# A convolution-attention hybrid on eight cores: seven of eight output blocks shared between engines, and one power per half in the last norm

### What does this kernel compute?

```python
t = t + linear_attn(_ln_t(t), ...)        # gives t_tok below
t = t + ffn(_ln_t(t), weight, bias)

def _ln_t(v, eps=1e-5):
    m = mean(v, -1); s = var(v, -1)
    return (v - m) / sqrt(s + eps)

def ffn(x, weight, bias):                 # value of the straight-through form
    w = sign(weight - mean(weight)) * mean(abs(weight))
    y = x @ w + bias
    return round(clip(y, -1, 1) * 7) / 7
```

### What was edited?

The constant F_SHARED, the number of blocks that ScalarE and GpSimd help to finish, goes from 6 to 7. In the second norm of layer 1 GpSimd issues one power of 4 columns per half in place of two of 2 columns, and z_scale waits for one signal per half.

```diff
-F_SHARED = 6
+F_SHARED = 7
...
             for hf in range(HF):
-                for i in range(4 * hf, 4 * hf + 4, 2):
-                    power(az[:, i:i + 2], vz[:, i:i + 2], z_pow_in, hf + 1, z_pow)
+                power(az[:, 4 * hf:4 * hf + 4], vz[:, 4 * hf:4 * hf + 4], z_pow_in, hf + 1, z_pow)
             for tt in range(F_SHARED):
                 pool.wait_ge(f2_ok, tt + 1)
...
             def z_scale(hf):
-                dve.wait_ge(z_pow, 2 * hf + 2)
+                dve.wait_ge(z_pow, hf + 1)
```

### What does the profiler show before the change?

How to read it: one execution, slowest core, us unless ns; L and a number is a source line. 1 busy time by engine, 2 the same in 40 slices (tenths; PEclk the granted TensorE clock), 3 DMA queues, 4 the chain that set the end, 5 groups by cost and what they waited for, 6 DMA issues and landing times.

```text
span 355.1 us, 7000 instructions; the slowest of 8 cores (353.2 to 355.1 us)
## 1 busy us (share of the span) xinstructions
PE 322.8 (91%) x2947; PEld 179.8 (51%) x2947; DVE 243.3 (69%) x381; ACT 216.6 (61%) x266; POOL 194.8 (55%) x105
## 2 busy tenths in 40 slices
PE   0189999999799999999999999898899999999992
PEld 0134444444266666666666677443555445455540
DVE  1698667765766767666666597227877456898896
ACT  1190564666889999999999999034766222412271
POOL 2169955910499999999999987100510000203153
PEclk9999999999999999999999999999899999999998
DMA  7993395200003031230301010000000000000014
GB/s 163 290 339 119 74 334 126 61 0 1 0 2 90 16 79 44 48 75 18 86 9 31 5 29 2 2 0 0 2 0 3 0 1 2 0 2 0 2 77 159
DMA packets 8303, 20.34 MB, mean 57 GB/s; under 512 B 1616, under 2 KB 2000, under 8 KB 7632
## 3 DMA queue, kind: packets, MB, share of 16 engines
q1 hardware_dynamic: 8272, 19.90, 19.8%
HBM read 11.49 MB, written 2.10 MB: 38 GB/s over the span
## 4 chain that ended last, share of the span: by engine, by line
PE 69%; DVE 10%; issue 8%; POOL 7%; DMA 3%; ACT 2%; SPq 0%; POOLq 0%; DVEq 0%; ACTq 0%
PE PS L318 10%; PE PS L320 10%; PE PS L319 10%; PE PS L413 6%; PE PS L478 5%; PE PS L477 5%; POOL RP L971 4%; DMA xn<-in_xT 3%; PE PS L499 3%; PE PS L501 3%; PE PS L497 3%; PE PS L365 3%; PE PS L376 2%; POOL x_lo L971 2%; DVE mx L1093 1%
## 5 line engine op out<-in xcount | busy, mean ns | idle before, releaser
L1093 DVE TENSOR_REDUCE mx<-PS 128x1 f32<-128x1024 f32 x64 | 78.4, 1224 | 37.4 <-PE PS L413 37.4
L971 POOL TENSOR_TENSOR RP<-RP 128x1024 f16<-128x1024 f32 x29 | 61.6, 2139 | 24.4 <-ACT RP L837 24.3
L837 ACT ACTIVATE RP<-PS 128x1024 f16<-128x1024 f32 x48 | 49.0, 1020 | 0.0
L477 PE MATMUL PS<-R 128*128 128x512 f16 x128 | 48.5, 379 | 0.3 <-DVE R L1079 0.3
L478 PE MATMUL PS<-R 65*128 65x512 f16 x128 | 48.7, 380 | 0.0
L833 ACT ACTIVATE RP<-PS 128x1024 f32<-128x1024 f32 x43 | 44.1, 1026 | 5.3 <-PE PS L478 2.1
L497 PE MATMUL PS<-V,RP 128*128 128x65 f16 x384 | 40.1, 193 | 1.2 <-POOL RP L971 1.2
L499 PE MATMUL PS<-V,RP 128*128 128x64 f16 x384 | 40.2, 194 | 0.0
L501 PE MATMUL PS<-V,RP 128*128 128x65 f16 x384 | 40.1, 192 | 0.0
L413 PE MATMUL PS<-R 128*128 128x512 f16 x128 | 38.1, 379 | 1.8 <-DVE mx L1093 1.8
L497 PEld LDWEIGHTS PS<-V,RP 128*128 128x128 f16 x384 | 35.6, 96 | 7.2 <-POOL RP L971 2.0
(11 more groups left out here) (217 smaller groups left out, 780.9 us busy)
## 6 DMA issues: line engine op xcount, KB each, us to landing
R<-R SPq DMA_DIRECT2D x48, 128.0 KB, 2.4
R<-in_w SPq DMA_DIRECT2D x1, 2048.0 KB, 14.4
out<-R SPq DMA_DIRECT2D x8, 256.0 KB, 2.0
xn<-in_xT SPq DMA_DIRECT2D x3, 512.0 KB, 7.6
RP<-in_w_pairs SPq DMA_DIRECT2D x3, 512.0 KB, 13.6
RP<-in_w_v SPq DMA_DIRECT2D x1, 1024.0 KB, 13.1
R<-in_w_ffn SPq DMA_DIRECT2D x1, 1024.0 KB, 18.6
R<-in_w_out SPq DMA_DIRECT2D x1, 1024.0 KB, 19.1
```

The source lines that it names most:

```text
L477: pe.matmul(dst, K1r[:, s1, kt], Q1r[:, s1, half(hf)], start=True, stop=False)
L971: nc.gpsimd.tensor_tensor(Pl[g % 4], P32[g % 3], Ph[g % 4], ALU.subtract).then_inc(plo, 1)
L1093: vec.tensor_reduce(mx[:, h % 2, tt:tt + 1], PS[:, 6:8, :], AX.XY, ALU.max).then_inc(mx_red, 1)
```

### How fast was the old version?

| what | value |
|---|---|
| median of 3 runs | 356.82 us |
| the profiled execution, its own time | 356.91 us |
| its span (slowest core, from first to last instruction) | 355.1 us |
| spans of the 8 cores | 353.2 to 355.1 us |
| granted TensorE clock, mean of each core | 0.990 to 0.991 |
| busy: PE, DVE, ACT, POOL | 91%, 69%, 61%, 55% of the span |
| block 6 on DVE: first pass, from 346.57 us | 0.74 us |
| block 7 on DVE: four passes, from 350.24 to 352.63 us | 0.74, 0.43, 0.43, 0.69 us |
| second z_scale on DVE (L1366) | at 340.43 us |
| first z_scale on DVE (L1366) | at 331.38 us |
| first-half powers on POOL, second one | 324.97 us, 0.70 us long |

### Did it help?

New time over old: 0.9981, so close to no change.

The changed kernel takes 356.38 us, the median of 19 runs, and the kernel before, timed beside it, 356.91 us. The ratio is 0.9981, with a 95% interval of 0.9974 to 0.9988: 0.19% faster, about 0.7 us. (One run in 19 of each kernel was a disturbed one of over 400 us and is left out of the ratio.)

The account below looks back on a forecast made before the run. VectorE was taken to set the pace at the kernel's end, TensorE not. The sum was 356.8 - 0.8 = 356.0 us, or 355.6 in the lucky order; predicted 355.95 us, range 355.3 to 356.6.

Parts of the forecast that it names:

- The order of passes at the end: End of the kernel: block 7's last clamp meets GpSimd's add, closing pass ends at 351.8 instead of 352.63, 0.8 us earlier.
- The alternative order: End of the kernel: block 7's last clamp precedes block 6's add; VectorE ends at 350.8, 1.3 us earlier, total 355.6.
- The power: Second norm of layer 1: no term; the two took 1.58 us from 334.71, their result read only at 340.43.
- The feared delay of block 0's clamp: Strongest way to a slower kernel: the four-column power holds up this clamp some 0.8 us; about 357.5; slower 0.06.
- The stores: End of the kernel: a store lands in 2.0 us; two issued close together may give back some tenths.
- the outcome within 0.2%: Whole kernel: time within 0.2% of before, chance 0.33, beside 0.61 for faster and 0.06 for slower.

Follow-up runs that it names:

- the one kernel in which this came up: Changed kernel with block 7's two clamps as scalar_tensor_tensor, reading a second tensor from SBUF: 356.39 us, ratio 0.9994 against the kernel before.

### Why was the prediction right, and where it was a little high?

**The main cause.** The kernel is faster because VectorE, whose chain of passes has no gap from block 2's first pass on and sets the end, has two passes fewer on block 6. They go to ScalarE and GpSimd, which had no work left there. From block 0's first pass to the end of the last VectorE pass the kernel took 18.09 us before and 17.33 after, the same on all eight cores within 0.02 us, and from there to the end of the span 2.47 and 2.42. With the seventh block shared and the powers left alone, the stretch was 17.32 us and the kernel 0.16% faster (0.06 to 0.25%): the shared block is all of the gain.

**The order of passes at the end** was forecast pass by pass and came out so. Taken from block 0's first pass, which started 0.61 us later in the profile after, the forecast against the trace is: block 7's first pass ends at about 349.0, measured 348.86, which changes nothing, as the clamp behind it waits for GpSimd's add of block 5; block 7's first clamp ends at 349.6, measured 349.60; GpSimd's add of block 6 starts at 349.58, measured 349.60; the second clamp ends at 351.1, measured 351.14; the last pass ends at 351.8, measured 351.87. The gain was forecast as 0.8 us and measured as 0.76 in the trace.

**Why only 0.8 us.** The two passes taken off block 6 cost VectorE 1.37 + 0.69 = 2.06 us. Most of that was given back. GpSimd's add of block 6 now runs beside block 7's second clamp, which took 1.50 us in place of the 0.43 that it had when nothing ran beside it: 1.07 us. Block 7's first clamp now comes early enough to meet the add of block 5, and took 0.71 in place of 0.43: 0.28 us. With 0.06 us saved on the gaps of the two passes, 2.06 + 0.06 - 1.07 - 0.28 gives 0.77, against the 0.76 between the two stretches: the starts are rounded. With the add of block 6 left out the clamp took 0.43 again, the stretch fell by a further 1.10 us to 16.23 and the kernel took 355.0 us, 0.48% under the one before. So the add of block 6 is what the change pays with: it moves the collision from block 6 to block 7 rather than ending it. The Trainium skill ("SBUF — State Buffer", section "Who interferes with whom") states that VectorE and GpSimd share one pair of SBUF ports as an exclusive lock, and that a VectorE instruction in a 2-port mode, or one with two inputs in SBUF, can be blocked by it; for these passes the traces agree (1.50 us beside the add, 0.43 without it). Which mode a pass ran in stands in no trace here.

**The alternative order,** in which block 7's second clamp slips in ahead of the add of block 6 for a gain of 1.3 us, did not come up: with the whole change and with the shared block alone, the add started 0.04 to 0.05 us ahead of the clamp on all eight cores, and the clamp took 1.49 to 1.50 us. The branch was also priced wrongly. Its terms don't give its sum: from 352.63 to the end of the add at 350.9 is 1.7 us, and 1.3 off 356.8 is 355.5, not 355.6. And it let the closing pass, which reads two tensors from SBUF, run beside the add in 0.69 us. With the clamps reading PSUM, so that nothing held them, the closing pass did meet the add, took 1.07 us, and the stretch fell by 0.47 us and not by the 1.0 that this order assumed. This cost the forecast little: the branch moved it from 356.0 to 355.95 only, and in the order that came the closing pass began at 351.79, after the add's end at 351.47, and met nothing.

**The power** was said to be no term of the sum, and was none: it takes 1.07 us in place of 1.58, and its result is read 4.6 us after it ends. The feared delay of block 0's clamp beside it didn't show either: the clamp took 0.43 us while the power ran.

**The stores** were said to give back some tenths perhaps. They gave back none: from the end of the last VectorE pass to the end of the span it is 2.45 to 2.57 us on the eight cores before and 2.42 to 2.53 after.

**Where it was off: the size of the total.** The forecast was 0.87 us less than before, with a chance of 0.61 that the gain is over 0.2%. The measured ratio is 0.9981, a gain of 0.19%, or 0.53 us between the medians. So the outcome within 0.2%, which had been given 0.33, is the one that came, by a margin far smaller than the interval. The interval of the ratio, 0.43 to 0.93 us, holds both the 0.76 of the trace and the forecast's 0.87, so the runs don't show that a term was too large. What the forecast left out is the scatter between cores: it put the trace's difference, 0.8 us, straight onto the time of the slowest of eight. The cores differ by more than that before the attention begins. In the profile after, the first weight load of the score matmuls starts at 42.8 us on one core and at 44.9 on the slowest:

```profile
L413 PEld LDWEIGHTS PS<-R x128: 95/98/99, 42.8 to 196.8; 128*128 128x128 f16 x128
L413 PEld LDWEIGHTS PS<-R x128: 95/98/99, 44.9 to 198.9; 128*128 128x128 f16 x128
```

(Length of one in ns as least, median and most, then first and last start, for these two cores.) Their spans are 353.0 and 354.9 us. From this load to block 0's first pass it is 290.2 to 290.4 us on every core, before and after, so the difference between cores is made before 45 us and carried to the end. The times of the changed kernel spread from 355.57 to 357.1 us, and a term of this size can't be read to a tenth from them. The mean over the eight cores scatters less: with the seventh block shared alone the mean span fell from 353.96 to 353.26 us, 0.70 us, beside 0.77 in the stretch. What makes the cores start the attention at different times was not tried and stays open.

### What carries over to other kernels?

When the tail of a kernel is one engine's chain, work handed to another engine is worth what the chain loses less what the new work does to the passes that remain: 2.06 us were taken off here, and 0.76 came through. Before handing elementwise work to GpSimd, look which VectorE passes will run beside it and where they read: a tensor_scalar from SBUF (the fast form, 0.43 us alone) and passes with two tensors in SBUF waited for GpSimd's add to finish; a tensor_scalar from PSUM, and the first pass with one tensor in PSUM and one in SBUF, did not. A difference under 0.3% is read from a stretch inside the trace that starts where the cores have already drifted apart, or from the mean over all cores and runs, not from the slowest core's total alone.

### What did the runs show of the hardware?

- A VectorE tensor_scalar from SBUF to SBUF (float32, 128x512) takes 0.43 us alone and waits for GpSimd's add to end: in block 7 it took 0.71 and 1.50 us and was over 0.27 to 0.28 us after the end of the add.
- A scalar_tensor_tensor with both tensors in SBUF takes 0.69 us alone and waits too: 0.99, 1.07 and 1.63 us, over 0.54 to 0.55 us after the add. The prediction had named the tensor_scalar alone as waiting. The Trainium skill ("SBUF — State Buffer", section "Who interferes with whom") states it for two SBUF inputs against a GpSimd instruction that reads SBUF, and these numbers agree.
- A tensor_scalar of the same size reading PSUM took 0.69 us inside an add of 1.26, and the first pass (one tensor in PSUM, one in SBUF) took 0.74 to 0.75 everywhere in this stage.
- The hold seems to be mutual: an add that began during a pass with two tensors in SBUF took 1.39 to 1.40 us in place of 1.26, on all eight cores of the one kernel in which this came up.
- GpSimd's power on 4 columns a row (1.07 us) didn't hold the fast tensor_scalar that ran wholly beside it (0.43 us, its time alone), so not every GpSimd instruction holds such a pass for its whole recorded length.
- For the same four columns, two powers of 2 columns took GpSimd 1.58 us and one of 4 columns 1.07.
